# Causal attention with a routed mixture of experts on one core: values two steps behind their scores, token tile turned in another bank

## The chip, the cores and the metric

The kernel runs on one core of one Trainium2 chip. The metric is the device time of one execution in microseconds (us), the median over several runs. The profile is that of one execution.

## The reference, cut to what matters

```python
x = source                                   # (32, 256, 128), float32
xn = layernorm(x)
x = x + attn(xn) + ffn(xn)

def attn(source):                            # 16 heads of 64
    q, k, v = (einsum("bld,hdk->bhlk", source, W) + b for W, b in ((Wq, bq), (Wk, bk), (Wv, bv)))
    scores = q @ k.T / sqrt(64) + mask       # causal mask
    attn = softmax(scores, axis=2)           # over the queries
    return concat_heads(attn @ v) @ Wc + bc

def ffn(x):                                  # 8 experts, top 2, and a shared one
    biased = softmax(x @ gate_w.T) + gate_b
    idx = top_k(biased, 2); weights = scores at idx
    y[e] = swiglu((x @ w1[e].T + b1[e]) * (x @ w3[e].T + b3[e])) @ w2[e].T + b2[e]
    return sum over the two chosen of weights * y[e]  +  the shared expert
```

The softmax runs over the queries, so its sum belongs to a key. The kernel divides the rows of V by it instead of the probabilities: the scaled values are `vs`.

## The kernel before

It is written by hand: each engine has its own program, in order, and semaphores are its only ties to the others. The loop runs over 32 sequences (b) of 256 tokens, each in 8 **steps** (s), one pair of heads to a step. Every engine has a function `sequence` that goes through the steps; what stands in it is the order of the work.

In step s PE (TensorE) does the scores of pair s (L937), the values of pair s-1 (`values`, L964), then the **unit** work, the projections of Q and K for pair s+2 (L803 to L805, `p_qk`), in odd steps that of V for two pairs (`p_v`), and the output projection of pair s-2 (`out_projection`, L974). A unit is 128 tokens of one expert. In s = 0 and 1 it is the shared expert on the sequence's own tokens; in s = 2 to 7 of b = 6 to 29 it is a tile of tokens gathered by their expert (`u.routed`). The unit of step s goes through these stages:

- POOL (GpSimd) copies its slots and gathers its tokens from DRAM to `xu` (`gather`, L600, L606), two steps ahead.
- PE turns the tile at the end of step s-1 (`turn_xu`, L866), into columns L to L+P of PSUM bank `p_o`, whose first L columns hold the values. ACT copies the high half of the turned tile (`xuT[0]`, L729), DVE subtracts it and has the low half (`xuT[1]`, L1264, semaphore `xuT_lo`).
- PE: `unit_in` (into `p_h`) in step s. DVE: `hb`, `hgl`, `gmin`, `lclip`; ACT: tanh (L733); DVE: `tg`, `act_a` (`unit_product`, `unit_clip`, `unit_gate`, `unit_linear`).
- PE turns `act_a` in step s+1 (`unit_turn`, L898, `p_t`), ACT copies it (`aT`), and `unit_out` (L906 or L911, L912) multiplies in step s+2, for a routed unit into columns 2P to 3P of `p_t`. ACT weighs the result (`yu`, L745) and POOL adds it to DRAM (`add_tile`, L621).

For the attention DVE masks the scores and takes their maxima (`mask_and_max`, L1235), ACT takes exponentials (`exps`, L716), DVE inverts the sums (L1250) and scales V (`vs`, L1257), in the same step; PE's values follow in the next. ACT moves the values out of `p_o` (`heads_evac`, `headsT`, L725), and the output projection of that pair follows one step later. `probs`, `denom`, `rdenom` and `vs` have two buffers each.

The first six sequences also prepare what routing needs: statistics, normalised groups of four tiles (`turn_xn`, `gate` and `split_xnT`, all through `p_t`), the choice of experts on DVE, and 128 scatters of slots by POOL (L587) in b = 3 to 7. Routed units begin with b = 6.

## Time and profile before

| | |
|---|---|
| median of 3 runs | 1278.87 us (1277.45 to 1279.4) |
| the profiled execution | 1277.11 us, of which the span is 1275.3 |
| PE | 1154.6 us busy, 91% |
| DVE | 1003.4 us, 79% |
| ACT | 930.7 us, 73% |
| POOL | 631.2 us, 49% |
| mean granted clock of PE | 0.98 of full |

How to read it: the engines' names are PE for matmuls and PEld for their weight loads, DVE for VectorE, ACT for ScalarE, POOL for GpSimd. L964 is line 964 of the kernel. A row of the timeline has a start in us from the beginning of the span, a duration in us, engine, line, operation, output<-inputs, and in brackets the idle time of the engine ahead of it and what released it. Where an instruction waits for several semaphores, the bracket names only one. From 387 to 1200 us PE is 784.7 us busy of 813; from 164 to 387 it is 183.5 of 223, with POOL at 170.7.

### The profile page before, as it was taken

Reading aid. Unit: us, or ns where it says so; the run is one execution under the profiler, and the core shown is the slowest. Engines: PE = TensorE matmul, PEld = TensorE weight load, DVE = VectorE, ACT = ScalarE, POOL = GpSimd, SP = SyncE. Lnnn points to the kernel's source line nnn. Section 1 sums busy time; section 2 is a strip of 40 time slices with the busy share of each in tenths; the row PEclk is TensorE's granted clock in tenths of the full one; section 3 lists DMA queues with packets and bytes.
Section 4 is the critical chain, followed back from the end, with each engine's and each line's share of the span. In section 5 each row is a group of like instructions: output and inputs, shape, how many; then the busy total and the mean of one; then the engine's idle time right before and its main releaser. Section 6 shows DMA issues by size and latency. Waiting matters only on the chain.

```text
span 1275.3 us, 33459 instructions
## 1 busy us (share of the span) xinstructions
PE 1154.6 (91%) x9266; PEld 968.4 (76%) x9266; DVE 1003.4 (79%) x4414; ACT 930.7 (73%) x3587; POOL 631.2 (49%) x669
## 2 busy tenths in 40 slices
PE   1989898885899999999999999999999999999995
PEld 1778776664777888888888888888888888888874
DVE  4776977954778888888888888888888888888863
ACT  2777576563767778777877787787787777778774
POOL 1333287777775555444455544445454444545300
PEclk9999899897999999999999999999999999999998
DMA  9685431010122222122222214222222222222121
GB/s 217 195 258 174 133 97 35 14 17 14 29 31 39 36 27 37 31 34 35 34 33 31 36 31 100 35 34 29 35 33 33 35 33 37 27 37 33 28 65 18
DMA packets 93856, 71.15 MB, mean 56 GB/s; under 512 B 19959, under 2 KB 86974, under 8 KB 93406
## 3 DMA queue, kind: packets, MB, share of 16 engines
q0 software_dynamic: 38208, 23.38, 14.9%
q1 hardware_dynamic: 47150, 41.45, 10.9%
q10 hardware_dynamic: 8320, 4.19, 1.3%
q8 instruction: 82, 1.34, 0.5%
q14 instruction: 96, 0.79, 0.2%
HBM read 42.33 MB, written 35.03 MB: 61 GB/s over the span
## 4 chain that ended last, share of the span: by engine, by line
PE 63%; POOL 10%; issue 10%; DVE 10%; ACT 2%; SPq 2%; DMA 1%; DVEq 0%; POOLq 0%; ACTq 0%
PE p_s L937 12%; PE p_o L964 11%; POOL slots_dram L587 8%; PE p_acc L974 6%; PE p_qk L803 3%; PE p_t L898 3%; PE p_qk L805 3%; PE p_qk L804 3%; PE p_h L803 3%; PE p_h L804 3%; PE p_h L805 3%; PE p_t L911 2%; DVE masked_s L1235 2%; PE p_v L805 2%; PE p_v L803 2%
## 5 line engine op out<-in xcount | busy, mean ns | idle before, releaser
L716 ACT ACTIVATE probs<-masked_s,neg_max 128x256 f32<-128x256 f32 (+1 forms) x1024 | 455.5, 448 | 163.7 <-DVE neg_max L1235 160.6
L1235 DVE CUSTOM_DVE_ANT_0 masked_s<-p_s,mask 128x256 f32<-128x256 f32 (+1 forms) x1024 | 304.6, 352 | 60.6 <-PE p_s L937 58.7
L621 POOL DMA_INDIRECT sum_dram<-yu,slot x144 | 228.5, 1586 | 202.6 <-ACT yu L745 159.3
L964 PE MATMUL p_o<-probs,vs 128*64 128x256 f32 (+1 forms) x2048 | 226.3, 341 | 49.5 <-DVE vs L1257 31.1
L606 POOL DMA_INDIRECT xu<-xn_dram,slot x144 | 150.9, 1048 | 224.9 <-PE p_o L866 126.2
L937 PE MATMUL p_s<-qk 64*128 64x256 f32 (+1 forms) x2048 | 239.1, 352 | 0.1
L964 PEld LDWEIGHTS p_o<-probs,vs 128*64 128x64 f32 x2048 | 131.9, 137 | 121.4 <-DVE vs L1257 70.2
L705 ACT ACTIVATE qk<-p_qk,bqk 128x256 f32<-128x256 f32 x512 | 213.2, 472 | 4.1 <-DMA bv_bb<-in_L_attn_bv 3.8
L937 PEld LDWEIGHTS p_s<-qk 64*128 64x128 f32 x2048 | 178.1, 188 | 34.9 <-issue 3.4
L1271 DVE TENSOR_TENSOR hb<-p_h,b 128x512 f32<-128x512 f32 x208 | 143.3, 689 | 72.0 <-PE p_h L805 71.2
L716 ACT ACTIVATION_READ_ACCUMULATOR probs<-masked_s,neg_max 128x1 f32 x1024 | 194.7, 190 | 0.0
L974 PE MATMUL p_acc<-wc,headsT 128*128 128x128 f32 x1024 | 156.9, 276 | 2.3 <-DVE yout L1298 1.3
L803 PE MATMUL p_qk<-xT,wqkv 128*128 128x256 f32 x512 | 150.3, 294 | 3.8 <-DVE xT L1351 2.0
L805 PE MATMUL p_qk<-xT,wqkv 128*128 128x256 f32 x512 | 144.9, 283 | 0.0
L587 POOL DMA_INDIRECT slots_dram<-pairs,slot_row x128 | 125.5, 981 | 38.9 <-issue 38.0
L804 PE MATMUL p_qk<-xT,wqkv 128*128 128x256 f32 x512 | 144.1, 281 | 0.0
L974 PEld LDWEIGHTS p_acc<-wc,headsT 128*128 128x128 f32 x1024 | 136.3, 191 | 4.1 <-issue 2.8
L733 ACT ACTIVATE th<-gmin 128x128 f32<-128x128 f32 x208 | 64.4, 309 | 93.3 <-DVE gmin L1277 93.3
L803 PEld LDWEIGHTS p_qk<-xT,wqkv 128*128 128x128 f32 x512 | 97.6, 191 | 20.0 <-issue 7.7
L1257 DVE TENSOR_TENSOR vs<-vb,rdenom 128x256 f32<-128x256 f32 x256 | 107.4, 419 | 1.7
L804 PEld LDWEIGHTS p_qk<-xT,wqkv 128*128 128x128 f32 x512 | 97.6, 191 | 8.8
L390 POOL TENSOR_SCALAR xg<-xg,moments,rstd 128x128 f32<-128x128 f32 x60 | 50.0, 867 | 108.0 <-DMA xg<-in_L_attn_source 92.5
(156 smaller groups left out, 2419.1 us busy)
## 6 DMA issues: line engine op xcount, KB each, us to landing
xnT_dram<-xnT SPq DMA_DIRECT2D x32, 256.0 KB, 3.2
xT<-xnT_dram SPq DMA_DIRECT2D x30, 256.0 KB
xg<-in_L_attn_source SPq DMA_DIRECT2D x16, 256.0 KB, 4.7
xs<-in_L_attn_source ACTq DMA_DIRECT2D x8, 512.0 KB, 6.1
xn_dram<-xg SPq DMA_DIRECT2D x16, 256.0 KB, 4.2
sum_dram<-yout POOLq DMA_DIRECT2D x32, 128.0 KB
xu<-xn_dram,slot POOLq DMA_INDIRECT x144, 2.6
sum_dram<-yu,slot POOLq DMA_INDIRECT x144
```

The lines of the kernel that those rows point to most:

```text
L587: pool.indirect_dma_start(out=slots_dram[h][:, :], out_offset=bass.IndirectOffsetOnAxis(ap=slot_row[:, h, c, t:t + 1], axis=0), in_=pairs[ ...
L606: pool.indirect_dma_start(out=xu[:, u.j % 2, :], out_offset=None, in_=xn_dram[:, :], in_offset=bass.IndirectOffsetOnAxis(ap=slot[:, u.j, 0 ...
L621: pool.indirect_dma_start(out=sum_dram[:, :], out_offset=bass.IndirectOffsetOnAxis(ap=slot[:, u.j, 0:1].bitcast(U32), axis=0), in_=yu[:, u ...
L705: ins = act.activation(qk[:, p % 2, j, :], p_qk[:, j * L:(j + 1) * L], ACT.Identity, bias=bqk[:, j, p:p + 1])
L716: ins = act.activation(probs[:, p % 2, hh, cols], masked_s[:, p % 2, hh, cols], ACT.Exp, bias=neg_max[:, p % 2, hh, kt:kt + 1], scale=-1.0 ...
L803: pe.matmul(dst, stat[0], mov[0], start=start, stop=False, **kw)
L804: pe.matmul(dst, stat[1], mov[0], start=False, stop=False, **kw)
L805: return pe.matmul(dst, stat[0], mov[1], start=False, stop=stop, **kw)
L937: ins = pe.matmul(p_s[hh][:, QOFF[kt]:QOFF[kt] + QCOLS[kt]], qk[rows, p % 2, 1, kt * P:(kt + 1) * P], qk[rows, p % 2, 0, kt * P:L], start= ...
L964: ins = pe.matmul(p_o[rows, kt * P:L], vs[:, p % 2, kt, rows], probs[:, p % 2, hh, QOFF[kt]:QOFF[kt] + QCOLS[kt]], start=(kt == 0), stop=( ...
L974: ins = pe.matmul(p_acc[:, tt * P:(tt + 1) * P], headsT[:, p % 2, tt * P:(tt + 1) * P], wc[:, p, :], start=(p == 0 and tt == 0), stop=Fals ...
L1235: ins = dve.tensor_tensor_reduce(out=masked_s[:, p % 2, hh, cols], in0=p_s[hh][:, cols], in1=mask[:, 0:QCOLS[kt]], scale=-SCALE, scalar=-M ...
```

## The change

Line numbers of the changed kernel are about 5 to 10 higher than those before.

- The values of a pair stand two steps behind its scores. `probs`, `denom`, `rdenom` and `vs` have three buffers, and who writes them waits for `av_done` of the pair three back. The reciprocal and `vs` of pair s-1 stand right behind the masks of step s on DVE. `headsT` and the output projection of pair s-2 stand in step s, behind its values.
- The turned tile goes to columns 3P to 4P of bank `p_t`. It is turned behind the values and ahead of `unit_turn`, both its halves are taken earlier in ACT's and DVE's step, and `unit_out` of the same step waits for the low half of the tile just turned.
- `wait_read` gathers the waits of PE for readers of `p_t`; it stands behind the values in every step.
- POOL gathers three steps ahead, across the end of a sequence too.
- The raw and ordered biases of the start share the storage of `xu` and `yu`.

```diff
+        probs = sb("probs", [P, 3, 2, SW])
         neg_max = sb("neg_max", [P, 2, 2, KT])
-        denom = sb("denom", [P, 2, KT, 2])
-        rdenom = sb("rdenom", [P, 2, KT, 2])
+        denom = sb("denom", [P, 3, KT, 2])
+        rdenom = sb("rdenom", [P, 3, KT, 2])
         vb = sb("vb", [P, KT, 2 * P])
-        vs = sb("vs", [P, 2, KT, P])
+        vs = sb("vs", [P, 3, KT, P])
...
+
+        bias13_raw = xu[0:2 * NE].rearrange("p a d -> p (a d)")
+        bias13 = yu[0:2 * NE].rearrange("p a d -> p (a d)")
...
-                    nxt = unit(b, s + 2)
-                    if s + 2 < STEPS and nxt.routed:
+                    nxt = unit(b, s + 3) if s + 3 < STEPS else unit(b + 1, s + 3 - STEPS)
+                    if nxt.routed:
                         gather(nxt)
                     u = unit(b, s - 3)
...
-                if hh == 0 and not (is_int(b) and b == 0 and p < 2):
-                    act.wait_ge(av_done, PAIRS * b + p - 1)
+                n3 = (PAIRS * b + p) % 3
+                if hh == 0 and not (is_int(b) and b == 0 and p < 3):
+                    act.wait_ge(av_done, PAIRS * b + p - 2)
...
-                act.activation(xuT[0][:, u.q, :], p_o[:, L:L + P], ACT.Copy).then_inc(xuT_hi, 1)
+                act.activation(xuT[0][:, u.q, :], p_t[:, 3 * P:4 * P], ACT.Copy).then_inc(xuT_hi, 1)
...
                     exps(b, s, 0)
                     if unit(b, s - 1).there:
                         evac_aT(unit(b, s - 1))
-                    if not (is_int(b) and b == 0 and s == 0):
-                        heads_evac(*((b, s - 1) if s else (b - 1, PAIRS - 1)))
+                    u = unit(b, s + 1)
+                    if s + 1 < STEPS and u.routed:
+                        split_xu(u)
+                    if not (is_int(b) and b == 0 and s < 2):
+                        heads_evac(*((b, s - 2) if s >= 2 else (b - 1, s - 2 + PAIRS)))
...
                     exps(b, s, 1)
                     if unit(b, s).there:
                         tanh(unit(b, s))
-                    u = unit(b, s + 1)
-                    if s + 1 < STEPS and u.routed:
-                        split_xu(u)
                     if unit(b, s - 2).routed:
                         weigh(unit(b, s - 2))
...
             def turn_xu(u, b, s):
 
                 pe.wait_ge(xu_in[u.j % 2], 16 * ((u.r - u.j % 2) // 2 + 1) if is_int(u.r) else 8 * (u.r - u.j % 2) + 16)
-                pe.wait_ge(heads_ready, PAIRS * b + s)
-                pe.transpose(p_o[:, L:L + P], xu[:, u.j % 2, :], ident[:, :]).then_inc(xuT_done, 1)
+                pe.transpose(p_t[:, 3 * P:4 * P], xu[:, u.j % 2, :], ident[:, :]).then_inc(xuT_done, 1)
...
-            def unit_turn(u, b, s):
-                pe.wait_ge(a_ready, u.n + 1)
+            def wait_read(b, s):
 
                 g = group_at(b, s, 2)
                 if g is not None:
@@ -895,13 +896,20 @@
                     pe.wait_ge(logits_ready, g + 1)
                 if unit(b, s - 3).routed:
                     pe.wait_ge(yu_ready, unit(b, s - 3).r + 1)
+                if unit(b, s).routed:
+                    pe.wait_ge(xuT_lo, unit(b, s).r + 1)
+
+            def unit_turn(u):
+                pe.wait_ge(a_ready, u.n + 1)
                 pe.transpose(p_t[:, P:2 * P], act_a[:, u.q, :], ident[:, :]).then_inc(aT_done, 1)
 
             def unit_out(u, b, s):
                 pe.wait_ge(aT_ready, u.n + 1)
-                nxt = unit(b, s - 1)
+                nxt, turned = unit(b, s - 1), unit(b, s + 1)
                 if nxt.there:
                     pe.wait_ge(aT_ready, nxt.n + 1)
+                if s + 1 < STEPS and turned.routed:
+                    pe.wait_ge(xuT_lo, turned.r + 1)
...
-            def values(b, p, turned):
+            def values(b, p):
 
 
                 pe.wait_ge(v_scaled, PAIRS * b + p + 1)
-                if turned and turned.routed:
-                    pe.wait_ge(xuT_lo, turned.r + 1)
                 if not (is_int(b) and b == 0 and p == 0):
                     pe.wait_ge(heads_ready, PAIRS * b + p)
...
-                        ins = pe.matmul(p_o[rows, kt * P:L], vs[:, p % 2, kt, rows],
-                                        probs[:, p % 2, hh, QOFF[kt]:QOFF[kt] + QCOLS[kt]],
+                        ins = pe.matmul(p_o[rows, kt * P:L], vs[:, (PAIRS * b + p) % 3, kt, rows],
+                                        probs[:, (PAIRS * b + p) % 3, hh, QOFF[kt]:QOFF[kt] + QCOLS[kt]],
...
-                    if pair_before(b, s, 1):
-                        values(*pair_before(b, s, 1), u)
+                    if pair_before(b, s, 2):
+                        values(*pair_before(b, s, 2))
+                    wait_read(b, s)
+                    if nxt:
+                        turn_xu(nxt, b, s)
                     if unit(b, s - 1).there:
-                        unit_turn(unit(b, s - 1), b, s)
+                        unit_turn(unit(b, s - 1))
                     if u.there:
                         unit_in(u, par)
...
                     if pair_before(b, s, 2):
                         out_projection(*pair_before(b, s, 2))
-                    if nxt:
-                        turn_xu(nxt, b, s)
                     if out_u.there:
                         unit_out(out_u, b, s)
...
+            values(B - 1, PAIRS - 2)
             out_projection(B - 1, PAIRS - 2)
-            values(B - 1, PAIRS - 1, None)
+            values(B - 1, PAIRS - 1)
             out_projection(B - 1, PAIRS - 1)
...
             def scale_values(b, p):
                 dve.wait_ge(rdenom_done, PAIRS * b + p + 1)
                 dve.wait_ge(v_biased, PAIRS // 2 * b + p // 2 + 1)
-                if not (is_int(b) and b == 0 and p < 2):
-                    dve.wait_ge(av_done, PAIRS * b + p - 1)
-                dve.tensor_tensor(vs[:, p % 2].rearrange("p t (h k) -> p t h k", h=2),
+                n3 = (PAIRS * b + p) % 3
+                if not (is_int(b) and b == 0 and p < 3):
+                    dve.wait_ge(av_done, PAIRS * b + p - 2)
+                dve.tensor_tensor(vs[:, n3].rearrange("p t (h k) -> p t h k", h=2),
                                   vb[:, :, :].rearrange("p t (h k) -> p t h k", h=4)[:, :, 2 * (p % 2):2 * (p % 2) + 2, :],
-                                  rdenom[:, p % 2].unsqueeze(3).to_broadcast([P, KT, 2, DK]), ALU.mult).then_inc(v_scaled, 1)
...
-                dve.tensor_tensor(xuT[1][:, u.q, :], p_o[:, L:L + P], xuT[0][:, u.q, :].bitcast(F32), ALU.subtract).then_inc(xuT_lo, 1)
+                dve.tensor_tensor(xuT[1][:, u.q, :], p_t[:, 3 * P:4 * P], xuT[0][:, u.q, :].bitcast(F32), ALU.subtract).then_inc(xuT_lo, 1)
...
                     mask_and_max(b, s)
                     if s == 2 and not (is_int(b) and b == 0):
                         finish(b - 1, 1 - par)
+                    if s or b:
+                        before = (b, s - 1) if s else (b - 1, PAIRS - 1)
+                        invert_denom(*before)
+                        scale_values(*before)
                     if s % 2 == 0:
...
                     if u.there:
                         unit_product(u, expert)
-
-                    invert_denom(b, s)
-                    if u.there:
-                        unit_clip(u)
-                    scale_values(b, s)
-                    if u.there:
-                        unit_gate(u)
                     if s + 1 < STEPS and unit(b, s + 1).routed:
                         split_xu(unit(b, s + 1))
                     if u.there:
+                        unit_clip(u)
+                        unit_gate(u)
                         unit_linear(u)
```

**PE, a routed even step (s = 6 of b = 16), its end and the beginning of the next.** `p_t<-ident,act_a` is `unit_turn`, `p_o<-ident,xu` the turn of the token tile, `p_t<-w2T,aT` is `unit_out`, `p_s` are scores and `p_o<-probs,vs` values. Before:

```order
L866 MATMUL p_o<-ident,xu 128x128 [waits heads_ready,xu_in1]
L911 ISA [waits aT_ready]
L911 MATMUL p_t<-w2T,aT 128x128
L912 REGISTER_ALU
L912 MATMUL p_t<-b2r,ones 128x128
L937 MATMUL p_s<-qk 128x256 [waits masked,qk_ready]
L937 MATMUL p_s<-qk 128x256
L937 MATMUL p_s<-qk 128x128 x2
L987 TENSOR_LOAD tile_expert
L987 ISA x2
L964 MATMUL p_o<-probs,vs 64x256 [waits heads_ready,xuT_lo,v_scaled]
```

Of the change, the same step behind its scores:

```order
L970 MATMUL p_o<-probs,vs 64x256 [waits heads_ready,v_scaled]
L970 MATMUL p_o<-probs,vs 64x256
L970 MATMUL p_o<-probs,vs 64x128 x2
L868 MATMUL p_t<-ident,xu 128x128 [waits xu_in1,xuT_lo,yu_ready]
L904 MATMUL p_t<-ident,act_a 128x128 [waits a_ready]
L806 ISA [waits xuT_lo,h_biased]
```

and its end:

```order
L980 MATMUL p_acc<-wc,headsT 128x128 [waits heads_ready]
L980 MATMUL p_acc<-wc,headsT 128x128
L919 ISA [waits xuT_lo,aT_ready]
L919 MATMUL p_t<-w2T,aT 128x128
L920 REGISTER_ALU
L920 MATMUL p_t<-b2r,ones 128x128
L945 MATMUL p_s<-qk 128x256 [waits masked,qk_ready]
```

The turn has moved behind the values (its wait for `xuT_lo` is for the tile of the step before). The wait for the low half of the tile just turned has moved from the values of the next step to `unit_out`, ahead of the next scores.

**DVE, the same kind of step, from V's bias to the low half of the turned tile.** `vb` is V with its bias, `hb` and `hgl` the unit's product, `xuT` the low half. Before:

```order
L1245 TENSOR_TENSOR vb<-p_v,bv_bb 128x512 [waits v_proj,v_scaled]
L1324 TENSOR_LOAD tile_expert
L1324 ISA x2
L1271 ISA [waits h_done,hgl_done]
L1271 TENSOR_TENSOR hb<-p_h,b 128x512
L1273 TENSOR_TENSOR hgl<-hb 128x256 [waits h_biased]
L1250 RECIPROCAL rdenom<-denom 128x4 [waits probs_ready]
L1277 TENSOR_SCALAR gmin<-hgl 128x128 [waits hgl_done]
L1278 TENSOR_SCALAR lclip<-hgl 128x128
L1257 TENSOR_TENSOR vs<-vb,rdenom 128x256 [waits av_done,v_biased,rdenom_done]
L1283 SCALAR_TENSOR_TENSOR tg<-th,gmin 128x128 [waits tanh_done]
L1264 TENSOR_TENSOR xuT<-p_o,xuT 128x128 [waits xuT_hi]
```

Of the change, from the end of the masks:

```order
L1259 RECIPROCAL rdenom<-denom 128x4 [waits probs_ready]
L1267 TENSOR_TENSOR vs<-vb,rdenom 128x256 [waits av_done,v_biased,rdenom_done]
L1253 TENSOR_TENSOR vb<-p_v,bv_bb 128x512 [waits v_proj,v_scaled]
L1338 TENSOR_LOAD tile_expert
L1338 ISA x2
L1281 ISA [waits h_done,hgl_done]
L1281 TENSOR_TENSOR hb<-p_h,b 128x512
L1283 TENSOR_TENSOR hgl<-hb 128x256 [waits h_biased]
L1274 TENSOR_TENSOR xuT<-p_t,xuT 128x128 [waits xuT_hi]
```

Reciprocal and `vs` now stand ahead of `vb`, and `xuT` directly behind `hgl`.

**ACT, the middle of a routed step.** `probs` are the exponentials. Before:

```order
L716 ACTIVATE probs,denom<-masked_s,neg_max 128x256 [waits masked,av_done]
L716 ACTIVATE probs,denom<-masked_s,neg_max 128x128
L737 ACTIVATE aT<-p_t 128x128 [waits aT_done]
L725 ACTIVATE headsT<-p_o 128x256 [waits wc_done,av_done]
L716 ACTIVATE probs,denom<-masked_s,neg_max 128x256 [waits masked]
L716 ACTIVATE probs,denom<-masked_s,neg_max 128x128
L733 ACTIVATE th<-gmin 128x128 [waits g_ready]
L729 ACTIVATE xuT<-p_o 128x128 [waits xuT_done]
```

Of the change:

```order
L718 ACTIVATE probs,denom<-masked_s,neg_max 128x128
L739 ACTIVATE aT<-p_t 128x128 [waits aT_done]
L731 ACTIVATE xuT<-p_t 128x128 [waits xuT_done]
L727 ACTIVATE headsT<-p_o 128x256 [waits wc_done,av_done]
L718 ACTIVATE probs,denom<-masked_s,neg_max 128x256 [waits masked]
L718 ACTIVATE probs,denom<-masked_s,neg_max 128x128
```

`xuT` has moved from behind both halves of the exponentials to a place ahead of `headsT`.

## Rows read from the trace of the kernel before

**Rows 1.** The page: the clock row (tenths in 40 slices), the chain, the values' group

```profile
PEclk9999899897999999999999999999999999999998
...
PE p_s L937 12%; PE p_o L964 11%; POOL slots_dram L587 8%; PE p_acc L974 6%; PE p_qk L803 3%; PE p_t L898 3%; PE p_qk L805 3%; PE p_qk L804 3%; PE p_h L803 3%; PE p_h L804 3%; PE p_h L805 3%; PE p_t L911 2%; DVE masked_s L1235 2%; PE p_v L805 2%; PE p_v L803 2%
...
L964 PE MATMUL p_o<-probs,vs 128*64 128x256 f32 (+1 forms) x2048 | 226.3, 341 | 49.5 <-DVE vs L1257 31.1
```

**Rows 2.** The timeline of PE, one sequence (b = 17)

```profile
715.19 0.92 PE L937 MATMUL p_s<-qk 64*128 64x256 f32 x8
...
724.19 0.92 PE L937 MATMUL p_s<-qk 64*128 64x256 f32 x8
...
728.28 0.92 PE L937 MATMUL p_s<-qk 64*128 64x256 f32 x8
...
747.31 0.92 PE L937 MATMUL p_s<-qk 64*128 64x256 f32 x8
748.59 0.87 PE L964 MATMUL p_o<-probs,vs 128*64 128x256 f32 x8 [0.35 <-issue]
...
752.50 0.92 PE L937 MATMUL p_s<-qk 64*128 64x256 f32 x8
```

**Rows 3.** The timeline of all engines, step s6 of b = 16

```profile
705.85 0.92 PE L937 MATMUL p_s<-qk 64*128 64x256 f32 x8
...
706.70 0.87 PE L964 MATMUL p_o<-probs,vs 128*64 128x256 f32 x8
706.95 0.42 DVE L1235 CUSTOM_DVE_ANT_0 masked_s<-p_s,mask 128x256 f32<-128x256 f32 x1 [0.49 <-PE p_s L937]
...
707.59 0.48 PE L803 MATMUL p_h<-w,xuT 128*128 x1
...
708.07 0.69 DVE L1245 TENSOR_TENSOR vb<-p_v,bv_bb 128x512 f32<-128x512 f32 x1
...
708.74 0.37 ACT L725 ACTIVATE headsT<-p_o 128x256 f32<-128x256 f32 x1
708.75 0.69 DVE L1271 TENSOR_TENSOR hb<-p_h,b 128x512 f32<-128x512 f32 x1
...
709.51 0.30 PEld L911 LDWEIGHTS p_t<-w2T,aT 128*128 128x128 f32 x2
...
710.00 0.73 PEld L937 LDWEIGHTS p_s<-qk 64*128 64x128 f32 x8
...
710.11 0.20 DVE L1277 TENSOR_SCALAR gmin<-hgl 128x128 f32<-128x128 f32 x1
...
710.69 0.28 DVE L1283 SCALAR_TENSOR_TENSOR tg<-th,gmin 128x128 f32<-128x128 f32 x1
...
710.89 0.28 DVE L1264 TENSOR_TENSOR xuT<-p_o,xuT 128x128 fp32r<-128x128 f32 x1
...
711.25 0.66 PEld L964 LDWEIGHTS p_o<-probs,vs 128*64 128x64 f32 x8 [0.52 <-DVE vs L1257]
```

**Rows 4.** The timeline of DVE, step s2 of b = 18, behind the masks

```profile
763.71 0.42 DVE L1298 TENSOR_TENSOR yout<-p_acc,out_bias 128x256 f32<-128x256 f32 x1
764.05 0.68 DVE L1245 TENSOR_TENSOR vb<-p_v,bv_bb 128x512 f32<-128x512 f32 x1
764.65 0.68 DVE L1271 TENSOR_TENSOR hb<-p_h,b 128x512 f32<-128x512 f32 x1
765.36 0.43 DVE L1273 TENSOR_TENSOR hgl<-hb 128x256 f32<-128x256 f32 x1
765.71 0.17 DVE L1250 RECIPROCAL rdenom<-denom 128x4 f32<-128x4 f32 x1
```

**Rows 5.** The timeline of DVE, a step without a unit

```profile
263.79 0.18 DVE L1250 RECIPROCAL rdenom<-denom 128x4 f32<-128x4 f32 x1 [1.10 <-ACT probs L716]
264.00 0.42 DVE L1257 TENSOR_TENSOR vs<-vb,rdenom 128x256 f32<-128x256 f32 x1
```

**Rows 6.** The scatters' line: duration ns min/median/max, first and last start us

```profile
L587 POOL DMA_INDIRECT slots_dram<-pairs,slot_row x128: 954/959/1209, 164.0 to 382.2; - x128
```

14 lines of the change are left out of this document (8 added, 6 removed).

## Prediction

> **What bounds the kernel now.** I began with the page: PE is busy 91% of the span. Its idle time in front of the value matmuls (L964) is 49.5 us in all, so a change that only removes it is worth at most 49.5 us, 4% [rows 1]. The chain of waits names PE's lines most, and among them POOL's slot scatters (L587) with 8% [rows 1]: in b = 3 to 7 POOL is busy almost without a gap and PE waits for it. The scatters run from 164.0 to 382.2 [rows 6]. Behind it lie 21 alike sequences of eight steps (b = 9 to 29) and six steps of b = 8, 21.75 sequences in all: there the change is won or lost.
>
> The timeline of PE through one of these sequences gives the start of the scores of each step. I call it T, and s0 to s7 the steps. s0 and s1 together take 9.00 us (715.19 to 724.19), s2 4.09, s7 5.19, the whole sequence 37.31 [rows 2]; s6 takes 4.15, without a gap (705.85 to 710.00 in the sequence before it [rows 3]). Odd steps hold the V projection. An odd step has a gap behind its scores: values start 748.59 - 747.31 = 1.28 us after T in s7, where 0.85 is the scores' own time (705.85 to 706.70, and the same in each unstalled step), so 0.43 is lost. Such gaps come in s3 (0.59), s5 (0.47) and s7, and a small one in s1 (0.08), read in the same way from the nine rows of scores of which five stand in [rows 2]: 1.57 us in all. Without them a sequence would be 35.74.
>
> The page blames these gaps on vs (L1257) or on nothing. The timeline says otherwise: DVE's low half of the turned tile (L1264) starts at 710.89 and lasts 0.28, and PE's weight load for the values starts at 711.25, 0.08 after its end [rows 3]. Values wait for it because turned tile and values share the bank p_o. So what holds PE today is DVE's queue up to xuT_lo, and xuT_lo is what I follow through the change.
>
> **The change, part by part.** *Values two steps back, third buffers.* No matmul is added or removed. vs is made right behind the masks, a whole step before its use, and av_done is awaited for pair p-3. The value wait goes: at most 1.57 us of a sequence. What is late next is the question.
>
> *Heads.* values(s-2), headsT on ACT and out_projection(s-2) now stand in one step; before, headsT had a step to spare. ACT's headsT starts at 708.74, T + 2.89, and lasts 0.37 [rows 3]. With split_xu ahead of it (about 0.15 more, an estimate: its own 0.26 less the overlap) it ends at T + 3.41, where PE wants it at T + 3.2 in an even step: 0.2 to 0.3 us, even steps only. In steps s4 and s6 a later wait swallows it. In steps without a unit (b < 6 and b = 30, 31) headsT is ready at about T + 3.1 (no aT ahead of it), and PE, without unit_in, wants it at T + 2.4, so there the old gap for vs in every second step is replaced by one of 0.7: I take 0, bounds -4 and +5 us for all of them together.
>
> *The turned tile in p_t.* turn_xu moves from the end of a step to behind the values, and unit_out of the same step, which writes p_t, gets a wait for xuT_lo of the same tile, in s1 to s6. Queued behind it on PE are the scores of the next step, for which DVE and ACT wait. On DVE, split_xu stands behind masks, reciprocal, vs, vb (even steps), hb and hgl. Engines work in order, so an even step becomes one closed chain. Its pieces:
> - scores to masks: 706.95 - 705.85 = 1.10; masks: 708.07 - 706.95 = 1.12 [rows 3];
> - reciprocal to vs: 264.00 - 263.79 = 0.21 [rows 5]; vs 0.42, plus 0.04 because vb now waits for v_scaled of the vs just ahead = 0.46;
> - vb to hb: 764.65 - 764.05 = 0.60; hb to hgl 0.71; hgl to the next 0.35 [rows 4];
> - the low half 0.28, to PE's load 0.08, and from the load of unit_out to the load of the next scores 710.00 - 709.51 = 0.49 [rows 3].
>
> Sum: 1.10 + 1.12 + 0.21 + 0.46 + 0.60 + 0.71 + 0.35 + 0.28 + 0.08 + 0.49 = **5.40** us against 4.15 now, for s6 and just as for s4. s2 has finish() in the chain as well (764.05 - 763.71 = 0.34 [rows 4]) and a shorter unit_out (-0.06): 5.68, against 4.09 now.
>
> *Odd steps.* There hb is released by PE. unit_in starts at T + 1.74 (707.59), with the turn ahead of it T + 1.85, and hb 1.16 later (708.75 - 707.59) [rows 3]: T + 3.01. Then 0.71 + 0.35 + 0.28 + 0.08 + 0.49 gives 4.92 for s5 and 4.86 for s3 (shorter unit_out). s7 has no tile to turn: 5.19 - 0.43 = 4.76.
>
> *s0 and s1.* s0 has no wait for xuT_lo but a full DVE queue: masks, vs, vb, hb (T + 3.49), hgl (4.20), gmin (4.66), tanh and tg 0.58 behind gmin (710.69 - 710.11 [rows 3], formerly covered by vs, now idle), act_a (5.55), next masks from 5.8. s1's masks could start at 4.2 + 1.1 = 5.3, so DVE is 0.5 late, and hb, low half and unit_out follow it: s0 and s1 end at 5.8 + 1.12 + 0.21 + 0.34 + 0.71 + 0.35 + 0.28 + 0.08 + 0.49 = 9.4. In s1 to s6 DVE is free in time, since it has idled while PE did unit_out and scores.
>
> A sequence: 9.40 + 5.68 + 4.86 + 5.40 + 4.92 + 5.40 + 4.76 = **40.42**, 3.11 us above 37.31. Of b = 8 only s2 to s7 count: +2.7. 21 x 3.11 + 2.7 = **+68 us**.
>
> *Gather three steps ahead.* Same instructions on POOL, one step earlier. POOL has 6 to 7 us of work in a step of b = 6 and 7 and stays the bound there; the tile reaches PE about a step earlier, but PE now needs it early in the step and has the rest of it still to do. Net I take -1, bounds -6 and +3. In the steady part POOL has some 4 us of work in a step of 5: covered.
>
> *wait_read* puts waits for xnT_lo, logits and yu_ready ahead of the turn, in all steps. In the first 160 us DVE is late with xnT_lo in steps with statistics, where PE stands today for vs at the same place: 0, bounds -3 and +5. *The end* has one more headsT exposed: +1. The shared storage of bias13 with xu and yu costs nothing, as its uses lie before the routing.
>
> Total 68 - 1 + 1 = +68 minus about 1 for the tail's odd steps = +67 on the profiled execution's own 1277.1: 1344. The median shown is 1.8 higher, 1278.9, so 1346 by that; I say 1345.
>
> **A rule weighed.** PE resumed 0.08 us after the low half was done although its columns of p_o are others [rows 3]. The Trainium skill (PSUM — Partial Sum Buffer, section on bank collisions) asks for guards by bank and quadrant, not by address. By it the new wait in unit_out cannot be left out, and it speaks against moving the tile into the bank that unit_out, unit_turn and the gate also write; with guards by address alone the sequence would be 35.74 and the time 1243.
>
> **The rivals.** (1) *The gaps simply go* and DVE is in time for the new wait: 21.75 x -1.57 = -34, 1243. The point from which this decides: the low half must end by T + 3.7 in even steps, where the chain puts it at T + 4.83; 1.1 us of DVE work would have to vanish. For it: DVE idles today. Against: it idles in odd steps, not in even ones. (2) *Only headsT is late*: 0.25 us in four even steps: 35.74 + 1.0 = 36.74, 21.75 x -0.57 = -12, 1265. It needs the same missing microsecond. (3) *The wait costs half*, because DVE's small operations close up more than the rows show: +1.5 a sequence, 1310. (4) *The clock falls*: the page's clock row shows 7 to 8 tenths only in slices in which PE stood for several us in a row, and 9 elsewhere [rows 1]; now PE would stand 1.2 us in every even step. If a tenth of the steady part ran at 1.2 GHz, at twice the matmul time, that adds about 5% of 870: +44, 1388. The Trainium skill (TensorE: Matmul & The Clock Gate, Part 1) holds the low clock to be the default that activity lifts, which would favour this rival; gaps of 0.4 to 1.1 us in the routed and late parts have not lowered it here. (5) The old gap could be bound by vs and not by xuT_lo; then the gain is as in (1), but the new chain is the same, since it contains both.
>
> **How the numbers follow.** Forecast 0.80; (1) 0.02; (2) 0.03; (3) 0.09; (4) 0.04; an unforeseen balance within 0.2% of before, about what a measurement can tell, 0.02. The forecast's own error: 0.15 us in each even step is 10 us, 0.4 in s0 and s1 is 9, the start and the gathers 5 to 10. That makes 1318 to 1366; reaching towards (3) I set the low end at 1313. Faster 0.05, same 0.02, slower 0.93.
>
> **What would show it.** Right: idle time ahead of unit_out (L919) with the low half as its true releaser, about 1.1 us in s2, s4 and s6, near 0 in s3 and s5; even steps of 5.4 and a sequence of 40.4 us; no gap ahead of values; PE busy 88% or so and DVE idle mostly behind its masks' wait for scores; the clock row as before. Wrong: unit_out without idle time, a sequence under 38 us, low clock in the steady part, or the extra time before 387 us.

## The result, and the profile after

The changed kernel takes **1413.0 us** (median, 1412.6 to 1415.2) against 1278.2 us for the kernel before beside it (1273.5 to 1279.4): ratio **1.106, 95% interval 1.104 to 1.108**. It is slower by 135 us, where I had forecast slower by 66. The profiled execution's span is 1411.0 us at a mean granted clock of 0.974; PE is busy 87% of it, DVE 75%, ACT 66%, POOL 45%.

In the changed kernel's numbering, scores are L945, values L970, turn_xu L868, unit_out L919 (routed) and L914 (shared), out_projection L980, the masks L1243, rdenom L1259, vs L1267, vb L1253, hb L1281, hgl L1283, the low half L1274, headsT L727. Four groups of PE by line; the numbers behind the bars are busy us, mean ns of one, and the idle us ahead of the group with its releasers:

```profile
L970 PE MATMUL p_o<-probs,vs 128*64 128x256 f32 (+1 forms) x2048 | 229.0, 346 | 0.0
...
L980 PE MATMUL p_acc<-wc,headsT 128*128 128x128 f32 x1024 | 173.6, 293 | 25.2 <-ACT headsT L727 24.4
...
L919 PE MATMUL p_t<-w2T,aT 128*128 x288 | 64.9, 307 | 62.8 <-DVE xuT L1274 59.4 <-issue 3.4
...
L914 PE MATMUL p_acc<-w2T,aT 128*128 128x128 f32 x128 | 28.7, 307 | 33.6 <-DVE xuT L1274 31.4
```

The gap of 49.5 us ahead of the values [rows 1] is gone to the last tenth. In its place PE stands 62.8 + 33.6 = 96 us ahead of unit_out, for the low half, and 25 us ahead of out_projection, for the heads. Gaps moved; they did not vanish, and they grew.

Step s4 of a steady sequence (b = 17), from the timelines of PE and DVE, answers to [rows 3]:

```profile
800.93 0.92 PE L945 MATMUL p_s<-qk 64*128 64x256 f32 x8
...
801.78 0.87 PE L970 MATMUL p_o<-probs,vs 128*64 128x256 f32 x8
...
802.03 0.42 DVE L1243 CUSTOM_DVE_ANT_0 masked_s<-p_s,mask 128x256 f32<-128x256 f32 x1 [0.41 <-PE p_s L945]
...
802.58 0.33 PE L868 MATMUL p_t<-ident,xu 128*128 128x128 f32 x1
...
803.15 0.17 DVE L1259 RECIPROCAL rdenom<-denom 128x4 f32<-128x4 f32 x1
...
803.36 0.43 DVE L1267 TENSOR_TENSOR vs<-vb,rdenom 128x256 f32<-128x256 f32 x1
...
803.82 0.69 DVE L1253 TENSOR_TENSOR vb<-p_v,bv_bb 128x512 f32<-128x512 f32 x1
...
804.41 0.71 PE L980 MATMUL p_acc<-wc,headsT 128*128 128x128 f32 x4
...
804.65 0.69 DVE L1281 TENSOR_TENSOR hb<-p_h,b 128x512 f32<-128x512 f32 x1
...
805.37 0.42 DVE L1283 TENSOR_TENSOR hgl<-hb 128x256 f32<-128x256 f32 x1
...
805.72 0.28 DVE L1274 TENSOR_TENSOR xuT<-p_t,xuT 128x128 fp32r<-128x128 f32 x1
...
806.25 0.48 PE L919 MATMUL p_t<-w2T,aT 128*128 x2 [1.12 <-DVE xuT L1274]
...
806.72 0.92 PE L945 MATMUL p_s<-qk 64*128 64x256 f32 x8
```

It lasts 5.79 us (800.93 to 806.72) against 4.16 before. DVE goes from the masks (802.03) to the end of the low half (806.00) with nothing in between but its own work and a gap of 0.14 us ahead of hb, and PE, done with out_projection long before, stands 1.12 us. The closed chain of the prediction is there, piece by piece. Two pieces are longer than I had them: vb to hb is 804.65 - 803.82 = 0.83 us, not 0.60, and unit_out starts 0.25 us after the low half ends (806.00 to 806.25), where I had 0.08. The odd step behind it:

```profile
809.12 0.39 PE L808 MATMUL p_h<-w,xuT 128*128 x1
...
809.15 0.43 DVE L1267 TENSOR_TENSOR vs<-vb,rdenom 128x256 f32<-128x256 f32 x1
...
809.98 0.69 DVE L1281 TENSOR_TENSOR hb<-p_h,b 128x512 f32<-128x512 f32 x1 [0.40 <-PE p_h L808]
...
811.05 0.28 DVE L1274 TENSOR_TENSOR xuT<-p_t,xuT 128x128 fp32r<-128x128 f32 x1
...
811.59 0.48 PE L919 MATMUL p_t<-w2T,aT 128*128 x2 [0.22 <-DVE xuT L1274]
...
812.06 0.92 PE L945 MATMUL p_s<-qk 64*128 64x256 f32 x8
```

It lasts 5.34 us (to 812.06), like s5 of the kernel before, but for another reason: hb starts 3.26 us after the scores, not 3.01, although vs is done at 809.58. From the start of vs to that of hb it is 0.83 us again.

The lengths of the eight steps of one undisturbed steady sequence, read from the starts of the scores in the timelines of PE (b = 18 or a neighbour), and the start of b = 8, which closes the part with setup and routing:

| kernel | s0 | s1 | s2 | s3 | s4 | s5 | s6 | s7 | sum | b = 8 starts | time |
|---|---|---|---|---|---|---|---|---|---|---|---|
| before | 4.05 | 4.95 | 4.09 | 5.38 | 4.16 | 5.34 | 4.15 | 5.18 | 37.3 | 377.1 | 1276 to 1278 |
| forecast | | 9.40 with s0 | 5.68 | 4.86 | 5.40 | 4.92 | 5.40 | 4.76 | 40.4 | 377 | 1345 |
| changed | 4.24 | 5.37 | 5.94 | 5.14 | 5.79 | 5.34 | 5.80 | 4.76 | 42.4 | 394.1 | 1413.0 |
| e1 low half ahead | 4.25 | 4.93 | 4.93 | 5.17 | 5.42 | 5.20 | 5.39 | 5.31 | 40.6 | 386.1 | 1364.3 |
| e2 register load ahead | 4.24 | 5.37 | 5.70 | 4.96 | 5.67 | 5.09 | 5.57 | 4.76 | 41.4 | 388.5 | 1383.3 |
| e3 values alone | 4.24 | 5.12 | 4.29 | 6.09 | 4.35 | 5.76 | 4.35 | 5.66 | 39.9 | 386.9 | 1346.5 |
| e4 tile alone | 4.05 | 5.06 | 5.03 | 4.90 | 5.09 | 5.09 | 5.09 | 4.75 | 39.1 | 376.5 | 1318.5 |
| e5 fewer waits | 4.24 | 5.37 | 5.93 | 5.15 | 5.79 | 5.34 | 5.80 | 4.76 | 42.4 | 391.6 | 1406.7 |
| e6 heads first | 4.06 | 5.55 | 5.94 | 5.14 | 5.80 | 5.33 | 5.80 | 4.76 | 42.4 | 380.3 | 1401.2 |
| e7 e1 and e2 | 4.25 | 4.93 | 5.58 | 5.64 | 5.47 | 5.50 | 5.39 | 5.33 | 42.1 | 386.2 | 1395.7 |
| e8 reordered | 4.05 | 4.87 | 4.09 | 5.05 | 4.16 | 4.99 | 4.15 | 4.86 | 36.2 | 376.3 | 1252.0 |
| e9 e8, values two back | 4.05 | 4.85 | 4.10 | 5.04 | 4.16 | 5.00 | 4.15 | 4.85 | 36.2 | 378.1 | 1248.6 |
| e10 e8, load ahead | 4.22 | 5.16 | 4.57 | 5.26 | 5.38 | 5.18 | 5.17 | 4.90 | 39.8 | 377.6 | 1331.5 |
| e11 vs behind | 4.24 | 4.98 | 5.03 | 4.90 | 5.12 | 5.08 | 5.09 | 4.76 | 39.2 | 384.6 | 1331.6 |
| e12 tile turned early | 4.06 | 4.86 | 4.09 | 5.21 | 4.16 | 5.08 | 4.15 | 4.96 | 36.6 | 384.2 | 1260.4 |

So 17 of the 135 us arise ahead of b = 8, 116 between there and b = 30, and some 3 at the end. I had forecast -1, 68 and 0 for these.

### The profile page after: what moved, and what is told of

It reads as the page before. It is cut to its first block, busy times and chain, and to the rows that moved or that the text cites. A ratio compares the mean times of both kernels' runs of the same rounds, so it can differ in the third digit from the quotient of the medians.

```text
span 1411.0 us, 33371 instructions
## 1 busy us (share of the span) xinstructions
PE 1223.8 (87%) x9266; PEld 992.5 (70%) x9266; DVE 1062.9 (75%) x4414; ACT 929.7 (66%) x3587; POOL 634.8 (45%) x669
## 4 chain that ended last, share of the span: by engine, by line
PE 57%; DVE 23%; issue 10%; POOL 3%; ACT 3%; SPq 2%; DVEq 2%; DMA 1%; POOLq 0%; ACTq 0%
PE p_s L945 14%; PE p_o L970 8%; PE p_acc L980 6%; DVE masked_s L1243 5%; DVE hb L1281 4%; PE p_t L919 4%; DVE vs L1267 3%; PE p_qk L806 3%; POOL slots_dram L588 3%; DVE hgl L1283 2%; PE p_qk L808 2%; PE p_qk L807 2%; PE p_h L806 2%; PE p_h L808 2%; PE p_h L807 2%
## 5 line engine op out<-in xcount | busy, mean ns | idle before, releaser
L1243 DVE CUSTOM_DVE_ANT_0 masked_s<-p_s,mask 128x256 f32<-128x256 f32 (+1 forms) x1024 | 306.1, 354 | 165.3 <-PE p_s L945 163.0
L945 PE MATMUL p_s<-qk 64*128 64x256 f32 (+1 forms) x2048 | 240.4, 354 | 0.0
L970 PE MATMUL p_o<-probs,vs 128*64 128x256 f32 (+1 forms) x2048 | 229.0, 346 | 0.0
L945 PEld LDWEIGHTS p_s<-qk 64*128 64x128 f32 x2048 | 178.7, 188 | 34.9 <-issue 2.7
L980 PE MATMUL p_acc<-wc,headsT 128*128 128x128 f32 x1024 | 173.6, 293 | 25.2 <-ACT headsT L727 24.4
L1281 DVE TENSOR_TENSOR hb<-p_h,b 128x512 f32<-128x512 f32 x208 | 143.2, 689 | 56.8 <-PE p_h L808 35.0
L970 PEld LDWEIGHTS p_o<-probs,vs 128*64 128x64 f32 x2048 | 126.7, 139 | 70.8 <-issue 5.2
L980 PEld LDWEIGHTS p_acc<-wc,headsT 128*128 128x128 f32 x1024 | 136.0, 192 | 49.7 <-ACT headsT L727 46.6
L919 PE MATMUL p_t<-w2T,aT 128*128 x288 | 64.9, 307 | 62.8 <-DVE xuT L1274 59.4
L1267 DVE TENSOR_TENSOR vs<-vb,rdenom 128x256 f32<-128x256 f32 x256 | 109.4, 427 | 8.8
L806 PEld LDWEIGHTS p_qk<-xT,wqkv 128*128 128x128 f32 x512 | 99.4, 194 | 20.1 <-issue 7.7
L807 PEld LDWEIGHTS p_qk<-xT,wqkv 128*128 128x128 f32 x512 | 99.2, 194 | 9.6
```

The source lines that it names most:

```text
L806: pe.matmul(dst, stat[0], mov[0], start=start, stop=False, **kw)
L807: pe.matmul(dst, stat[1], mov[0], start=False, stop=False, **kw)
L945: ins = pe.matmul(p_s[hh][:, QOFF[kt]:QOFF[kt] + QCOLS[kt]], qk[rows, p % 2, 1, kt * P:(kt + 1) * P], qk[rows, p % 2, 0, kt * P:L], start= ...
L970: ins = pe.matmul(p_o[rows, kt * P:L], vs[:, (PAIRS * b + p) % 3, kt, rows], probs[:, (PAIRS * b + p) % 3, hh, QOFF[kt]:QOFF[kt] + QCOLS[kt]],
L980: ins = pe.matmul(p_acc[:, tt * P:(tt + 1) * P], headsT[:, p % 2, tt * P:(tt + 1) * P], wc[:, p, :], start=(p == 0 and tt == 0), stop=Fals ...
L1243: ins = dve.tensor_tensor_reduce(out=masked_s[:, p % 2, hh, cols], in0=p_s[hh][:, cols], in1=mask[:, 0:QCOLS[kt]], scale=-SCALE, scalar=-M ...
```

## The experiments

Ratios are to the kernel before, run beside each on the same chip (medians 1276 to 1277), with 95% intervals. The code cuts below show only what matters of each edit.

**The two halves of the change apart.** The change does two things that need not go together: values two steps back, and the token tile turned early in p_t with the wait in unit_out.

e4 keeps the values one step back and does the tile part:

```
-                        values(*pair_before(b, s, 2))
+                        values(*pair_before(b, s, 1), u)
 (two buffers; reciprocal and scaled values of step s behind hgl and the low half)
```

> The other half: values one step behind with two buffers, vs at its old place, but the tile turned behind the values in bank p_t, low half directly behind hgl, unit_out waiting for it. Theory M: the chain of an even step is 1.10 + 1.12 + 0.60 + 0.71 + 0.35 + 0.28 + 0.24 + 0.49 = 4.9 us (no reciprocal and vs in it), odd steps about 5.05; a sequence 38.9 and the whole about 1278 + 35 = 1313, with no loss in the first 270 us. Rival N: no loss here at all, 1278 or less.

Measured 1318.5 us, ratio 1.032 (1.029 to 1.036), 5 us above theory M. The closed chain alone, with the reciprocal and vs behind hb as in the kernel before, costs 42 us. In the groups of PE by line the values wait 23 us for vs, none of it between 387 and 1200 us, and unit_out stands (33.1 us at L916, and 17.7 more in the shared form):

```profile
L967 PE MATMUL p_o<-probs,vs 128*64 128x256 f32 (+1 forms) x2048 | 224.3, 340 | 23.2 <-DVE vs L1262 22.4
...
L916 PE MATMUL p_t<-w2T,aT 128*128 x288 | 64.9, 307 | 33.1 <-DVE xuT L1269 32.9
```

e3 does the other half:

```
-                pe.transpose(p_t[:, 3 * P:4 * P], xu[:, u.j % 2, :], ident[:, :])
+                pe.transpose(p_o[:, L:L + P], xu[:, u.j % 2, :], ident[:, :])
 (behind out_projection; the values wait for the low half, unit_out does not)
```

> Half the change: values two steps behind their scores, with three buffers and vs behind the masks, but the tile is turned at the end of the step in the values' bank as before, and gathered two steps ahead. Theory M says that this half costs less than the other but is no gain: the values still wait for the low half, which DVE now reaches later since vs stands ahead of it: gap ahead of the values 0.7 to 0.9 in odd steps (0.4 to 0.5 before), a sequence 39 us, the whole about 1278 + 37 + 10 for a late headsT in the first steps = 1325. Rival N (this half is the whole loss, through headsT and out_projection in one step): 1380 or more. Rival G (this half alone gains, since the value wait goes): 1250.

Measured 1346.5 us, 1.055 (1.052 to 1.059), above what theory M had and far from both rivals. Step s3 in the timelines of PE and DVE shows why moving the values buys nothing:

```profile
920.48 0.92 PE L942 MATMUL p_s<-qk 64*128 64x256 f32 x8
...
922.22 0.28 DVE L1273 TENSOR_TENSOR xuT<-p_o,xuT 128x128 fp32r<-128x128 f32 x1
...
922.61 0.87 PE L969 MATMUL p_o<-probs,vs 128*64 128x256 f32 x8 [1.21 <-issue]
```

The values start 0.11 us after the low half, as before, only later: 2.13 us after the scores where an unstalled step has 0.85. The page labels that gap with "issue". In DVE's timeline vs and the reciprocal, which the change moved ahead of hb, stand ahead of the low half (from 918.75 on, 0.66 us), and vb to hb is 0.82 us (919.41 to 920.23), as in the changed kernel. Even without the new wait the change makes the old one longer.

**Which part of the chain is how long.** e1 takes the low half out of the chain, e2 the expert's register load, e7 both.

```
e1:                      bias_values(b, s // 2)
+                    if s + 1 < STEPS and unit(b, s + 1).routed:
+                        split_xu(unit(b, s + 1))
 ...
                         unit_product(u, expert)
-                    if s + 1 < STEPS and unit(b, s + 1).routed:
-                        split_xu(unit(b, s + 1))
e2: +                    expert = dve.value_load(tile_expert[0:1, bass.ds(u.r, 1)], ...)
                     mask_and_max(b, s)
 ...
-                    expert = dve.value_load(tile_expert[0:1, bass.ds(u.r, 1)], ...)
```

> The changed kernel with one thing different: DVE takes the low half of the turned tile right behind vb, ahead of hb and hgl. Theory M (PE waits in unit_out for the low half, and that wait closes a chain over all of DVE's queue ahead of it): hb, hgl leave the chain, about 1.1 to 1.3 us of each even step (5.80 to about 4.6) and 0.3 of each odd one; a sequence goes from 42.35 to about 37.5 us, and the whole from 1413 to about 1303. Rival N (two semaphore hops more per step, or the late headsT, cost the time wherever the low half stands): 1390 to 1413.

> The changed kernel with DVE's read of the expert number (the register load behind vb) moved ahead of the masks. vb to hb takes 0.83 us in the changed kernel where it took 0.60 before. Theory L (the register load now stands behind a wait of vs or vb and begins only there, so its own time lies open in the chain): even steps go from 5.80 to 5.57 and odd ones from 5.34 to 5.1, 5 or 6 steps of a sequence, 1.2 us of 42.35, and the whole from 1413 to about 1387. Rival (hb is slow for another reason, PE's unit_in or the bank): 1413.

e2 measured 1383.3 us, 1.083 (1.079 to 1.086), as theory L had it. In DVE's timeline vb to hb is 0.61 in the even step, and in the odd one hb comes 3.01 us after the scores (874.09), 0.25 sooner than in the changed kernel:

```profile
871.41 0.69 DVE L1253 TENSOR_TENSOR vb<-p_v,bv_bb 128x512 f32<-128x512 f32 x1
...
872.02 0.68 DVE L1281 TENSOR_TENSOR hb<-p_h,b 128x512 f32<-128x512 f32 x1
...
876.52 0.42 DVE L1267 TENSOR_TENSOR vs<-vb,rdenom 128x256 f32<-128x256 f32 x1
...
877.10 0.69 DVE L1281 TENSOR_TENSOR hb<-p_h,b 128x512 f32<-128x512 f32 x1 [0.16 <-PE p_h L808]
```

That is the 0.22 to 0.25 us: DVE's load of the expert's number, which stands between vb and hb. No row shows it; it is a gap. In the kernel before it stood at the same place and vb to hb was 0.60 all the same [rows 4]. What differs is that vb now waits for the vs just ahead of it. Where it does not, in e4 and e11, vb to hb is 0.59 and 0.60 in s2 (822.42 to 823.01, and 871.55 to 872.15), with the load in place.

e1 measured 1364.3 us, 1.069 (1.066 to 1.072): 49 us better than the changed kernel, and 61 above theory M, between its 1303 and the rival's 1390. PE no longer stands for the low half (0.2 us in all from 387 to 1200 us). From a step s3, and PE's out_projection in the s4 behind it:

```profile
935.98 0.42 DVE L1267 TENSOR_TENSOR vs<-vb,rdenom 128x256 f32<-128x256 f32 x1
...
936.74 0.29 DVE L1274 TENSOR_TENSOR xuT<-p_t,xuT 128x128 fp32r<-128x128 f32 x1 [0.33 <-ACT xuT L731]
...
937.57 0.69 DVE L1281 TENSOR_TENSOR hb<-p_h,b 128x512 f32<-128x512 f32 x1 [0.54 <-issue]
...
939.68 0.29 DVE L1301 SCALAR_TENSOR_TENSOR act_a<-lclip,tg 128x128 f32<-128x128 f32 x1
...
939.96 0.42 DVE L1243 CUSTOM_DVE_ANT_0 masked_s<-p_s,mask 128x256 f32<-128x256 f32 x1
...
942.33 0.71 PE L980 MATMUL p_acc<-wc,headsT 128*128 128x128 f32 x4 [0.44 <-ACT headsT L727]
```

The low half now waits 0.33 us for ACT's high half, the register load behind it holds DVE 0.54 us, and the masks of the next step start as soon as the activation is done. DVE has become a ring that never catches up with PE, and PE feels it through ACT: the masks start 2.06 us after the scores (937.90) instead of 1.10, the exponentials and the heads behind them come late, and out_projection waits 0.44 us.

> The changed kernel with both edits of the first two experiments: the low half subtracted right behind the steps' values on VectorE, ahead of the products' biases, and the register load of the expert's number ahead of the masks. Theory R (with the low half early VectorE became a ring that never catches up, 5.3 us a step, with 0.53 us idle for the register in odd steps and 0.24 in even ones, and masks directly behind the activation): the idle time goes, odd steps fall to TensorE's own 4.76, even ones by 0.24, about 38.9 us a sequence against 40.65: 1325 us, 1318 to 1335. Rival H (what is left is the wait for the heads behind the exponentials, whatever VectorE does): 1350 to 1364.

e7 measured **1395.7 us**, 1.094 (1.092 to 1.096): slower than e1 by 31 us, where theory R gave 1325. Both theories were wrong (rival H had 1350 to 1364), and DVE's timeline and waits say how (us in all, times, longest):

```profile
958.83 0.29 DVE L1301 SCALAR_TENSOR_TENSOR act_a<-lclip,tg 128x128 f32<-128x128 f32 x1
...
959.75 0.42 DVE L1243 CUSTOM_DVE_ANT_0 masked_s<-p_s,mask 128x256 f32<-128x256 f32 x1 [0.62 <-issue]
```

```profile
DVE masked_s L1243 <- issue: 88.4, 141, 1.0
```

A register load ahead of the masks was all but free in e2 because DVE waited there for the scores: the gap ahead of the masks of an odd step s5 is 0.70 us without it (at 807.83) and with it (at 875.20). Only in s3 and s4 (b = 18) does it show, with gaps of 0.61 us, and in s4 the masks come, and the step ends, 0.10 later than in s6. Here nothing else is waited for, and the gap is 0.61 or 0.62 us in nine steps of ten, 0.97 in a few: 141 times, 88 us. The 0.23 us of e2 were only what stuck out.

e10 asks the same in a kernel that has none of the change, the reordered one of e8 below, with the same edit as e2:

> The reordered kernel (token tile in p_o, low half early, values one step back) with VectorE's register load of the expert's number put ahead of the masks. Theory R (a register load stops VectorE for 0.5 to 1 us unless it waits for something else there anyway; in this kernel the masks stand directly behind the activation, so nothing covers it): 0.3 to 0.6 us more in each of six routed steps a sequence, 1290 to 1325 us. Rival C (the load costs what the gap between vb and hb showed, 0.23 us, and is cheaper ahead of the masks, as in the second experiment): 1235 to 1253.

Measured 1331.5 us, 1.043 (1.041 to 1.046), against 1252.0 without the edit: 80 us for six moved register loads a sequence. The waits of DVE have

```profile
DVE masked_s L1237 <- issue: 86.4, 140, 1.0
```

so what it adds is about the gap itself. It is what theory R says, though 7 us above its range of 1290 to 1325, and far from rival C.

e11 takes the reciprocal and the scaled values out of the chain:

```
-                    if s or b:
-                        invert_denom(*before); scale_values(*before)
                     if s % 2 == 0:
                         bias_values(b, s // 2)
 ...
                         unit_product(u, expert); split_xu(...); gmin
+                    if s or b:
+                        invert_denom(*before); scale_values(*before)
 (two buffers for vb)
```

> The changed kernel with the reciprocal and the scaled values of the pair before moved behind the products' gate, the low half and gmin, into the gap in which VectorE waits for tanh, and a second buffer for the biased values so that vb need not wait for them; TensorE and ScalarE as changed. Theory M (a routed step of the changed kernel is VectorE's chain from the masks to the low half, and 0.67 us of it are the reciprocal and the scaled values): even routed steps fall from 5.8 to about 5.2, odd ones stay, since there the products of the step are awaited anyway: 40.5 us a sequence against 42.35, 1372 us, 1360 to 1386. Rival H (the even steps are set by something else, the heads or the resume of TensorE): 1400 to 1415.

Measured 1331.6 us, 1.043 (1.041 to 1.046): 81 us better than the changed kernel, twice what I expected. The even step s4 (b = 20, scores at 878.93) in the timelines of DVE and PE:

```profile
881.15 0.69 DVE L1253 TENSOR_TENSOR vb<-p_v,bv_bb 128x512 f32<-128x512 f32 x1
...
881.94 0.69 DVE L1281 TENSOR_TENSOR hb<-p_h,b 128x512 f32<-128x512 f32 x1
...
882.67 0.42 DVE L1283 TENSOR_TENSOR hgl<-hb 128x256 f32<-128x256 f32 x1
...
883.01 0.28 DVE L1274 TENSOR_TENSOR xuT<-p_t,xuT 128x128 fp32r<-128x128 f32 x1
...
883.54 0.48 PE L919 MATMUL p_t<-w2T,aT 128*128 x2 [0.42 <-DVE xuT L1274]
```

It lasts 5.08 us instead of 5.79, and it is no longer the chain of the prediction: hb starts 3.01 us after the scores, just as in the odd steps, so here too PE's products release it and not DVE's queue. That stopped the even steps at 5.09. In s2, where DVE's queue still rules, 0.91 us went (5.94 to 5.03): the 0.67 of the two operations and the 0.23 of the register load, as vb to hb is 0.60 again. I had left the odd steps and s1 as they were; they fell too, by 0.25 and 0.39, since in the odd ones hb is back at 3.01 us after the scores. So the 81 us are the price of the place of the two operations together with the register load that it laid open, and 9 of them lie ahead of b = 8, where 4 belong to one execution (see the start, below).

**The start.** e5 and e6 ask what cost 17 us ahead of b = 8.

```
e5: -                    wait_read(b, s)
    +                    if nxt or unit(b, s - 1).there:
    +                        wait_read(b, s)
e6: +                    heads_evac(...)          # ACT: headsT
                         exps(b, s, 0)
     ...
    -                    heads_evac(...)
```

> The changed kernel, with the group of waits for reads of the p_t bank made only in steps in which a token tile or an activation is turned (as the kernel before did), and no longer in every step; all else as changed. It asks where the 17 us come from that the first eight sequences lost. Theory H (they come with the values two steps back: out_projection waits for heads that ScalarE copies behind its exponentials): these waits cost nothing, 1413 us, 1408 to 1415. Rival W (the waits for reads, which now stand in steps that had none, hold TensorE at the start): 1396 to 1402.

> The changed kernel, with ScalarE's copy of the head outputs ahead of the step's first exponentials instead of behind them, the transposed activation and the high half. Theory H (the start loses by out_projection's wait for the heads): the first eight sequences get back some 10 us, step 0 of each later sequence its 0.2 us (4 us in all), and the even steps of the steady sequences nothing, since the low half holds the output products there anyway: 1399 us, 1394 to 1405, about 42.1 us a steady sequence. Rival W (the waits for reads cost the start): 1408 to 1415. Rival A (the copy ahead makes the high half, and by it the low half, later): above 1415.

e6 measured 1401.2 us, 1.098 (1.096 to 1.100), as theory H had it: b = 8 starts at 380.3, 13.8 us sooner. The steady sequence stays at 42.4. In b = 1 steps s4 and s6 fell from 5.26 back to 4.63 us each. In the waits of PE between 70 and 270 us the kernel before has the first of these lines and the changed one the second in its place:

```profile
PE p_o L964 <- DVE vs L1257: 13.0, 12, 2.3
```

```profile
PE p_acc L980 <- ACT headsT L727: 14.0, 16, 2.6
```

The waits themselves are as long as before, so they are not the whole of it. The granted clock was lower as well: 0.88 against 0.97 from 36 to 80 us, 0.86 against 0.93 from 130 to 180 and 0.91 against 0.96 from 180 to 260. Which of the two brought the other no run took apart; e6 has 1.00, 0.83 and 0.96 in these stretches, but e5, with the heads late as in the changed kernel, has 1.00, 0.86 and 0.96, so the clock does not simply follow the heads. e5 measured 1406.7 us, 1.102 (1.100 to 1.104): 6 us less than the changed kernel, a little under what H gave and above W's range. Its trace is of its slowest run (1410.7) and at b = 8 only 2.5 us ahead of the changed kernel's. Steps s2 and s3 of b = 0, 17.3 us in the changed kernel's profile, take 13.0 to 13.1 in those of e2 and e5; as e2 has all the waits for reads, those 4 us belong to that execution and not to the waits. They are also in the 13.8 us above. Whether the waits for reads cost the 6 us or a part of them stays open.

**A version that beats both.** e8 leaves the change out and moves the low half of the kernel before:

```
ACT:  -                    tanh(unit(b, s))
       split_xu(u)
      +                    tanh(unit(b, s))
DVE:   unit_clip: gmin ahead, lclip behind
       scale_values(b, s)
      +                    split_xu(unit(b, s + 1))
       lclip; tg
      -                    split_xu(unit(b, s + 1))
       act_a
```

> The kernel before, with values one step back and the token tile in p_o as it was, and only the order changed: ScalarE takes the high half ahead of tanh, and VectorE subtracts the low half right behind gmin and the scaled values, ahead of the other clip, tg and the activation. Theory M (the 1.1 us ahead of the values of odd steps was the low half, not the scaled values): the gap shrinks by 0.3 to 0.5 us three times a sequence: 36.3 us a sequence against 37.3, 1256 us, 1248 to 1266. Rival V (the gap was bound by the scaled values, which stay where they were): 1274 to 1284.

Measured **1252.0 us, 0.981 (0.979 to 0.983)**: the old gap ahead of the values was the low half's, and 0.32 to 0.35 us of it went from each of s3, s5 and s7. In the kernel before vs was done 0.4 us ahead of the low half (748.09 against 748.49 in s7), so it was not what the values waited for. Timelines of DVE and PE around the end of s3 (b = 20) and the start of s4 (scores at 831.05):

```profile
830.71 0.18 DVE L1252 RECIPROCAL rdenom<-denom 128x4 f32<-128x4 f32 x1 [0.40 <-ACT probs L716]
...
830.92 0.42 DVE L1259 TENSOR_TENSOR vs<-vb,rdenom 128x256 f32<-128x256 f32 x1
...
831.26 0.28 DVE L1266 TENSOR_TENSOR xuT<-p_o,xuT 128x128 fp32r<-128x128 f32 x1
...
831.91 0.87 PE L966 MATMUL p_o<-probs,vs 128*64 128x256 f32 x8
...
831.91 0.29 DVE L1295 SCALAR_TENSOR_TENSOR act_a<-lclip,tg 128x128 f32<-128x128 f32 x1
...
832.18 0.42 DVE L1237 CUSTOM_DVE_ANT_0 masked_s<-p_s,mask 128x256 f32<-128x256 f32 x1
```

DVE waits 0.40 us for the last exponentials, and its masks stand directly behind the activation. The masks of s3 started at 827.64, those of s4 at 832.18.

e9 adds the values two steps back, three buffers and the heads ahead of the exponentials, with DVE's order kept (`values(*pair_before(b, s, 2), u)`):

> The reordered kernel of the experiment before (token tile in p_o, high half ahead of tanh, low half right behind the scaled values) with one part of the change added: the values two steps behind their scores, three buffers, and the heads copied ahead of the first exponentials. VectorE's order is kept, the scaled values of a step stay in that step. Theory D (in the reordered kernel VectorE is the ring: its masks stand directly behind the activation in every routed step, 4.55 us a step, eight of them 36.4 us, the length of a sequence there): the values' place costs nothing and brings nothing, 1252 us, 1245 to 1260. Rival P (what is left ahead of the values in odd steps still sets the time): odd steps fall to 4.76, 35.5 us a sequence, 1228 to 1242. Rival H (the wait for the heads returns): above 1262.

Measured 1248.6 us, 0.979 (0.977 to 0.981), steps alike to 0.02 us: theory D. The two steps of slack, with the heads ahead of the exponentials, neither cost nor bring anything once vs and the reciprocal stay where they were. The 3 us between the two medians are not clear of the noise, as the two intervals overlap; of the two traces e9's is 2 us behind at b = 30 and 1.4 ahead at the end.

e12 turns the tile right behind unit_in on top of e9, with the low half behind gmin:

> The reordered kernel with values two steps back, and the token tile, still in p_o, now turned right behind the products' input instead of behind the projections; ScalarE takes the high half between the step's exponentials, and VectorE subtracts the low half behind gmin and ahead of the reciprocal, where it waited 0.40 us for the last exponentials in odd steps. The two steps of slack of the values make this possible, since the heads are out of p_o early in the step. Theory D (VectorE's ring of 4.55 us a step, with 0.40 us idle in odd steps, is what holds the reordered kernel): some 0.3 us go from each of steps 3, 5 and 7, down to TensorE's own 4.76 to 4.8: 35.5 us a sequence against 36.2, 1236 us, 1229 to 1243. Rival S (the odd steps are already TensorE's own, or the token tile's transfer comes too late for the earlier turn and holds TensorE): 1246 us or more.

Measured 1260.4 us, 0.986 (0.984 to 0.988), slower than e9 by 12 us and far from theory D; 6 us of the 12 lie ahead of b = 8, which no run took apart. The 0.40 us of DVE are gone, but low half, reciprocal and vs, now all ahead of tg, make the activation late, and PE waits for it in steps s3, s5 and s7:

```profile
837.10 0.28 DVE L1273 TENSOR_TENSOR xuT<-p_o,xuT 128x128 fp32r<-128x128 f32 x1
...
837.50 0.43 DVE L1266 TENSOR_TENSOR vs<-vb,rdenom 128x256 f32<-128x256 f32 x1
...
838.29 0.29 DVE L1302 SCALAR_TENSOR_TENSOR act_a<-lclip,tg 128x128 f32<-128x128 f32 x1
...
838.64 0.33 PE L903 MATMUL p_t<-ident,act_a 128*128 128x128 f32 x1 [0.20 <-DVE act_a L1302]
```

So the idle time of DVE was not what held e9's odd steps. What does is seen in e9's own timeline (b = 18): in s3 the values start 1.10 us after the scores, 0.25 late and 0.11 behind the low half; in s5 and s7 they start 0.03 and 0.04 late, and unit_in 0.12 and 0.08. The rest of the distance to the 4.76 that s7 reaches elsewhere is about 0.1 us that the turn of a tile takes on PE and that s7 does not have: out_projection to unit_out is 0.55 us in s5 (769.35 to 769.90) and 0.45 in s7 (778.45 to 778.90).

## Why the prediction was right and wrong

**Right: what is late next.** The values' gap went to nothing, a wait for the low half in unit_out took its place, and it closed a chain over DVE. e4 shows that wait at 42 us by itself, e11 the place of the reciprocal and the scaled values at 81. s0 and s1 came to 9.61 (forecast 9.40), s7 to 4.76 (4.76). The order of cost was right too: s2 longest, then s4 and s6.

**Wrong: the sizes of two terms, in the step "The turned tile in p_t".** "vb to hb: 0.60" was read where vb waited for nothing; the new wait of vb for vs, which I charged with 0.04, lays the register load open, and the term is 0.83 (e2: 0.61 when the load is moved away). "To PE's load 0.08" is 0.24 to 0.25 in the routed unit_out, the same in e2 and e11. Why it is more than for the values no run took apart; unit_out's routed form takes its weights by a register, and the values' matmuls do not. In its shared form, without such a register, it is 0.15 (the low half of s3 ends at 800.39, unit_out starts at 800.54). 0.23 + 0.17 = 0.40 is what s4 and s6 lack. In odd steps "hb at T + 3.01" is 3.26, again the register load (e2: 3.01). Step by step the forecast is short by 0.26, 0.28, 0.39, 0.42 and 0.40 in s2 to s6 and 0.21 in s0 and s1, 1.96 a sequence, 43 us in 21.75 sequences; with the steps that take longer now and then it is 116 - 68 = 48 of the 69 us that the forecast was short.

**Wrong: the step "Heads".** "Steps without a unit: I take 0, bounds -4 and +5." It was about 9 to 13 us: e6 gives back 13.8 ahead of b = 8, of which 4 belong to one execution of the changed kernel, and 12 in its median; e4, with the heads as before, loses nothing there. I had set one gap of 0.7 against the old gap for vs; but steps s4 and s6 of b = 1 had no old gap to set against it (4.63 us before, 5.26 after), and a lower granted clock went with the waits. **wait_read** at 0 is not borne out and not refuted: without it in the steps that had none, e5 is 6 us faster, but its trace shows no step in which the wait cost this. The end, taken at +1, came to 3 us. The gather was not tested by itself; e4, which has it, starts b = 8 at 376.5 against 377.1.

**The decomposition.** 1276.5 + 42 (the tile's wait, e4) + 13 (the values two back, heads late, e11 less e4) + 81 (reciprocal and scaled values ahead of hb, the changed kernel less e11) = 1413. The sum closes because each run differs from the next by one part, in this order. The parts are not independent: the second half of the change alone (e3) costs 70 us, and 42 + 70 is 112, not 135; and e11 and e6 give back 9 and 14 us ahead of b = 8, of 17 in all.

**The rivals.** (1) and (2) fell with the low half done at 5.07 us after the scores, against T + 3.7, and (3), the wait at half its cost, with a sequence that is 5.1 us longer and not 1.5. (5) fell with e8 and with the rows of the kernel before. (4), a low clock in the steady part, fell: from 600 to 1200 us the granted clock is 0.99, against 1.00 before, although PE stands about 1 us in three steps of eight. The rule that I weighed for it, that the low clock is what activity lifts (the Trainium skill, TensorE: Matmul & The Clock Gate, Part 1), can't be told from these rows either way: PE stayed busy 90% of that stretch.

## What to carry to other kernels

Before a wait is moved or a producer is given slack, find what else its engine does ahead of the next thing that is awaited. Here two operations that had become urgent for nobody were put ahead of one that everybody waited for, and undoing this alone gives back 81 of 135 us. A chain's terms read in the kernel before are lower bounds: what lies hidden there, a register load above all, comes out when the instruction ahead of it gets something to wait for.

## What was not expected of the hardware

A register load on DVE has no row of its own. It costs nothing between vb and hb of the kernel before, 0.23 us at the same place in the changed kernel, and 0.61 or 0.62 us in nine of ten cases between the activation and the masks (e7 and e10, 141 and 140 times). In three places where the instruction ahead of the load had to wait, the one behind it starts 0.83 us after that instruction's start: vb to hb (803.82, 804.65), vs to hb (809.15, 809.98), and in e1 the low half to hb (936.74, 937.57). When the load itself begins and ends no row shows. In the waits it appears as a wait for "issue", or under the semaphore of the next instruction.
